# Two-layer graph network on 8192 nodes: high and low halves for every hop of the first seven columns, and degree sums shared between GpSimd and VectorE

**Profiler page.** The page is one execution under the profiler, slowest core; times in us unless marked ns, Lnnn a source line. Parts: engine busy times, 40 slices in busy tenths (PEclk is TensorE's granted clock), DMA queues, the critical chain, the costliest instruction groups (busy, mean ns, idle before and its releaser), DMA issues.

```text
span 2640.6 us, 26275 instructions
## 1 busy us (share of the span) xinstructions
PE 2542.8 (96%) x8362; PEld 1530.4 (58%) x8362; DVE 1728.7 (65%) x1903; ACT 1416.5 (54%) x1611; POOL 1961.6 (74%) x1649
## 2 busy tenths in 40 slices
PE   5999999999999999999999999999999999999997
PEld 3555655565566566655666566665656565666443
DVE  3776776577657766676657666575566565665776
ACT  3666675466556655575456644465444466444123
POOL 3777698669887888698877878778778688886132
PEclk9999999989999999999999999999999999999999
DMA  9999998979979998797789889897897987788997
GB/s 239 263 263 266 239 243 240 208 173 237 254 183 230 229 267 189 206 249 221 219 220 219 204 208 248 218 221 187 211 240 188 237 194 188 201 210 195 257 287 168
DMA packets 495025, 588.82 MB, mean 223 GB/s; under 512 B 18340, under 2 KB 453544, under 8 KB 494888
## 3 DMA queue, kind: packets, MB, share of 16 engines
q10 hardware_dynamic: 243040, 315.59, 46.6%
q1 hardware_dynamic: 251848, 271.55, 42.0%
HBM read 548.80 MB, written 38.27 MB: 222 GB/s over the span
## 4 chain that ended last, share of the span: by engine, by line
PE 58%; POOL 14%; issue 4%; DMA 1%; DVE 1%; SPq 1%; ACT 1%; DVEq 0%; POOLq 0%; ACTq 0%
PE acc L866 17%; PE hop_ps L896 16%; PE lg L847 13%; PE hop_ps L903 10%; POOL degp L469 6%; POOL degp L471 5%; DMA nat<-in_adj 1%; POOL adj_lo L475 1%; DVE stats L1048 0%; PE hop_ps L915 0%; PE hop_ps L926 0%; PE hop_ps L925 0%; DVEq L1049 0%; POOL rs L517 0%; POOL sd L515 0%
## 5 line engine op out<-in xcount | busy, mean ns | idle before, releaser
L1012 DVE TENSOR_TENSOR sq<-lg,sq 128x1024 f32<-128x1024 f32 x512 | 624.5, 1220 | 785.4 <-ACT lg L648 785.0
L847 PE MATMUL lg<-q_sb,k_sb 128*128 128x512 f32 x3072 | 993.1, 458 | 16.0 <-DVE sq L1012 15.2
L1005 DVE STREAM_TRANSPOSE adjT<-nat 128x1024 f32<-128x1024 f32 x800 | 960.0, 1223 | 40.0 <-DMA nat<-in_adj 35.8
L866 PE MATMUL acc<-sq,m_sb 128*128 128x512 f32 x2048 | 971.8, 597 | 0.0
L648 ACT ACTIVATE lg<-lg,small 128x1024 f32<-128x1024 f32 x512 | 555.2, 1084 | 694.3 <-PE lg L847 679.0
L847 PEld LDWEIGHTS lg<-q_sb,k_sb 128*128 128x128 f32 x3072 | 578.7, 189 | 359.6 <-issue 228.8
L469 POOL TENSOR_TENSOR degp<-degp,adjT 128x512 f32<-128x512 f32 x496 | 637.5, 1285 | 55.6 <-DVE adjT L1005 13.6
L475 POOL TENSOR_TENSOR adj_lo<-adjT,adj_hi 128x1024 fp32r<-128x1024 f32 x210 | 498.0, 2378 | 227.7 <-ACT adj_hi L655 227.4
L471 POOL TENSOR_TENSOR degp<-degp,adjT 128x512 f32<-128x512 f32 x496 | 636.6, 1283 | 38.9
L866 PEld LDWEIGHTS acc<-sq,m_sb 128*128 128x128 f32 x2048 | 388.8, 191 | 345.8 <-issue 311.0
L644 ACT ACTIVATE sq<-adjT 128x1024 f32<-128x1024 f32 x512 | 537.8, 1050 | 93.5 <-DVE adjT L1005 81.7
(11 more groups left out here) (101 smaller groups left out, 750.9 us busy)
## 6 DMA issues: line engine op xcount, KB each, us to landing
nat<-in_adj SPq DMA_DIRECT2D x400, 512.0 KB, 7.4
nat<-in_adj ACTq DMA_DIRECT2D x400, 512.0 KB, 10.0
k_sb<-k_split ACTq DMA_DIRECT2D x56, 1024.0 KB, 9.9
m_sb<-messages ACTq DMA_DIRECT2D x56, 512.0 KB, 11.4
y_s<-y_split SPq DMA_DIRECT2D x21, 512.0 KB, 11.9
k_split<-k_sb SPq DMA_DIRECT2D x8, 1024.0 KB, 8.5
q_split<-sT SPq DMA_DIRECT2D x14, 512.0 KB, 10.3
q_sb<-q_split ACTq DMA_DIRECT2D x14, 512.0 KB, 11.3
```

What stands on the lines that cost most here:

```text
L847: last = nc.tensor.matmul(lg[g % 2][:, bank(slot)], k_sb[j % 2][:, kp, tile_at(2 * t.v + slot)], q_sb[:, qp, bank(h)], start=(kp == 0 and ...
L866: last = nc.tensor.matmul(acc[:, bank(h)], m_sb[j % 2][:, tile_at(2 * t.v + slot)], sq[g % SQR][:, bank(slot)], start=(at in (0, V) and sl ...
L1005: nc.vector.transpose(adjT[t.n % RING][:, :].rearrange("p (k c s) -> p k c s", k=2, s=BLK), nat[ch.buf][:, :, 2 * t.v * BLK:(2 * t.v + 2) ...
L1012: nc.vector.tensor_tensor(sq[g % SQR][:, :], lg[g % 2][:, :], sq[g % SQR][:, :], ALU.mult).then_inc(gated, 1)
```

**Old kernel.**

| | before |
|---|---|
| median of 3 runs | 2638.58 us (2636.71 to 2640.69) |
| profiled execution, its own time | 2642.46 us |
| its span | 2640.6 us |
| granted TensorE clock, mean | 0.988 of full |
| busy PE / DVE / ACT / POOL | 2542.8 / 1728.7 / 1416.5 / 1961.6 us |
| moved by DMA | 588.82 MB, 223 GB/s |

**Computes.**

```
x, adj: (8192, 128), (8192, 8192) float32; adj is symmetric in where it is nonzero, not in value
messages = x @ W_msg + b_msg; q = messages @ W_q; k = messages @ W_k
gates = sigmoid(q @ k.T / sqrt(128) + gate_bias) * adj * adj
upd = relu(concat(x, gates @ messages) @ W_upd + b_upd)
x1 = layernorm(x + layernorm(upd) * ln_gamma + ln_beta)
a_hat = adj + I; d = rsqrt(sum(a_hat, axis=-1))
h = relu((a_hat * d[:, None] * d[None, :]) @ x1 @ W1 + b1)
out = layernorm(x1 + h)
```

**Change tried.** All four tiles of a chunk hop in split form now, in all hops but those of the tail; y is kept and loaded as a high and a low part only, over all its 1024 columns. The ring of transposed tiles goes from six buffers to five, the squares from four to three. Where a step has three hops, the third tile's high and low halves are made within the step and not the step before. In the last 0, 4, 5, 7, 8, 9, 11 and 10 of the 16 gate chunks of the eight ranges (54 chunks, 216 gate tiles) GpSimd adds nothing to the degrees; VectorE sums the rows of the chunk as loaded, a quarter before each transposition, and TensorE adds the totals with four small matmuls a range. ScalarE makes the high halves ahead of the square. At the start the gate bias is requested on the other queue, and the second half of chunks 1 to 3 is requested between the first operations. In the last stage the buffers for the rows are the degree and row buffers, used in place.

```diff
 
-RING = 6
+RING = 5
 SPLIT = 2
-SQR = 4
+SQR = 3
 LEAD = 3
 HOP_START = 30
 KEPT_BACK = 7
-SPLIT_V = (1, 3)
+SUMMED = (0, 4, 5, 7, 8, 9, 11, 10)
 NAT = 4
...
@@ -119,7 +119,7 @@
         t.hop = len(self.hops)
         if t.v == 0:
             self.visits.append(Visit(t.block, t.col, bank, t.hop, fused=not t.hop_only))
-        if t.v in SPLIT_V and not kept:
+        if not kept:
             t.split = len(self.splits)
             self.splits.append(t)
         self.hops.append(t)
...
@@ -203,9 +202,11 @@
         adj_hi = [sb(f"adj_hi{n}", [P, CW], F32R) for n in range(SPLIT)]
         adj_lo = [sb(f"adj_lo{n}", [P, CW], F32R) for n in range(SPLIT)]
         sT = sb("sT", [P, N])
-        y_f = [sb(f"y_f{n}", [P, CW // 2]) for n in range(3)]
-        y_s = [sb(f"y_s{n}", [P, 2, CW // 2], F32R) for n in range(3)]
+        y_s = [sb(f"y_s{n}", [P, 2, CW], F32R) for n in range(3)]
         degp = sb("degp", [P, CW])
+        slots = sb("slots", [P, 2, C, 6])
+        total = sb("total", [P, 2 * C])
+        pick = sb("pick", [P, 7 * BLK])
         agg_col = sb("agg_col", [P, CW])
         rows_sb, res_sb = sb("rows_sb", [P, CW]), sb("res_sb", [P, CW])
         ident = sb("ident", [P, P])
...
@@ -305,6 +302,15 @@
             c, off = divmod(step - PRO[name], 2 * V)
             return c + 1 if off == 0 and 0 <= c < NC - 1 else None
 
+        def in_slots(g):
+            return g % RANGE // V >= RANGE // V - SUMMED[g // RANGE]
+
+        def pool_sums(g):
+            return sum(not in_slots(n) for n in range(g))
+
+        def slots_used(rg, h):
+            return sum(q % 2 == h for q in range(RANGE // V - SUMMED[rg], RANGE // V))
+
         def visits_before(step):
             return sum(sum(t.v == V - 1 for t in h) for h in plan.hops_of[:step])
 
...
@@ -329,9 +334,7 @@
         def y_whole(t, slot):
             if t.col == NC - 1:
                 return y_rows[:, tile_at(2 * t.v + slot)]
-            if t.v in SPLIT_V:
-                return y_f[late][:, tile_at(t.v - 1 + slot)]
-            return y_f[y_of(t)][:, tile_at(t.v + slot)]
+            return m_sb[0][:, tile_at(2 * t.v + slot)]
 
         def last_use(f):
             rg, c = fused_loads[f]
...
@@ -465,9 +475,9 @@
                     pool.wait_ge(deg_ps, rg)
                     nc.gpsimd.tensor_tensor(to, first, second, ALU.add).then_inc(deg_done, 2)
                 else:
-                    pool.wait_ge(deg_done, 2 * g)
+                    pool.wait_ge(deg_done, 2 * n)
                     nc.gpsimd.tensor_tensor(to, to, first, ALU.add).then_inc(deg_done, 1)
-                    pool.wait_ge(deg_done, 2 * g + 1)
+                    pool.wait_ge(deg_done, 2 * n + 1)
                     nc.gpsimd.tensor_tensor(to, to, second, ALU.add).then_inc(deg_done, 1)
 
             def low(t):
...
@@ -552,12 +560,15 @@
                 if t.split >= 0:
                     low(t)
             for step in range(STEPS):
-                if step < GATES:
+                if step < GATES and not in_slots(step):
                     degree(step)
                 if (c := at_pro("qlo", step)) is not None:
                     q_lo(c)
+                for t in plan.hops_of[step][SPLIT:]:
+                    if t.split >= 0:
+                        low(t)
                 if step + 1 < STEPS:
-                    for t in plan.hops_of[step + 1]:
+                    for t in plan.hops_of[step + 1][:SPLIT]:
                         if t.split >= 0:
                             low(t)
                 if (c := at_mid("beta", step)) is not None:
...
@@ -692,14 +702,14 @@
             def y_high(c):
                 act.wait_ge(y_rd, 2 * (c + 1))
                 act.wait_ge(hop_done, hops_before(min((c + 1) * RANGE, GATES)))
-                act.wait_ge(y_kept, 2 * DMA * c)
-                nc.scalar.activation(pairs(y_f[2][:, :]), units(y_rows, 0), ACT.Copy)
-                nc.scalar.activation(pairs(y_s[2][:, 0, :]), units(y_rows, 1), ACT.Copy).then_inc(yhi_rd, 1)
+                act.wait_ge(y_kept, DMA * c)
+                nc.scalar.activation(y_s[2][:, 0, :], y_rows, ACT.Copy).then_inc(yhi_rd, 1)
 
             def scale_z(c):
                 act.wait_ge(z_ps, c + 1)
-                act.wait_ge(agg_done, GATES)
-                act.wait_ge(o_rd, max(0, c - 1))
+                act.wait_ge(deg_ps, NC)
+                act.wait_ge(x1_rd, 2 * NC)
+                act.wait_ge(out_done[c % 2], A * DMA * (c // 2))
                 for k in range(KT):
                     last = nc.scalar.activation(f_t[c % 2][:, tile_at(k)], lg[c % 2][:, tile_at(k)], ACT.Copy,
                                                 scale=dinv[:, c * KT + k:c * KT + k + 1])
...
@@ -724,10 +732,7 @@
             for dst, src in ((w_q, W_q), (w_k, W_k), (w_msg, W_msg)):
                 act.dma_start(dst[:, :], src).then_inc(first_in, DMA)
             act.dma_start(bm_col[:, :], b_msg.rearrange("(d o) -> d o", o=1)).then_inc(first_in, DMA)
-            act.dma_start(gb_col[:, :], gate_bias.rearrange("(a b) -> a b", b=1).to_broadcast([P, 1])
-                          ).then_inc(first_in, DMA)
-            for n in range(NAT):
-                load_chunk(act, n, (2, 3))
+            load_chunk(act, 0, (2, 3))
             act.wait_ge(made, 5)
             act.wait_ge(wt_ps, 1)
             nc.scalar.activation(in_h[7][:, 3 * D:5 * D], lg[1][:, 0:2 * D], ACT.Copy).then_inc(wt_rd, 1)
@@ -735,31 +740,40 @@
             nc.scalar.activation(w_g, lg[1][:, 0:D], ACT.Copy).then_inc(wg_rd, 1)
             m_columns(0)
             q_hi(0)
+            load_chunk(act, 1, (2, 3))
             k_hi(0)
+            load_chunk(act, 2, (2, 3))
             square(0)
+            load_chunk(act, 3, (2, 3))
+            act.wait_ge(const_in, 8 * DMA)
             for t in plan.hops_of[0]:
                 if t.split >= 0:
                     high(t)
             for step in range(STEPS):
                 if step < GATES:
                     sigmoid(step)
+                for t in plan.hops_of[step][SPLIT:]:
+                    if t.split >= 0:
+                        high(t)
+                    if t.hop_only:
+                        next_chunk(t)
                 if step + 1 < GATES and (step + 1) % RANGE == 0:
                     load_q((step + 1) // RANGE, 1)
                 if step + 1 < GATES - V and (step + 1 + V) % RANGE == 0:
                     load_q((step + 1 + V) // RANGE, 0)
                 if (step + 1) % (2 * V) == 0 and NC <= (j := (step + 1) // (2 * V) + 1) < NC * NC:
                     load_k(j)
+                if step + 1 < STEPS:
+                    for t in plan.hops_of[step + 1][:SPLIT]:
+                        if t.split >= 0:
+                            high(t)
+                        if t.hop_only:
+                            next_chunk(t)
                 if step + 1 < GATES:
                     square(step + 1)
                     next_chunk(gates[step + 1])
                 if step % (2 * V) == 2 and NC <= (j := step // (2 * V) + 1) < NC * NC:
                     load_m(j)
-                if step + 1 < STEPS:
-                    for t in plan.hops_of[step + 1]:
-                        if t.split >= 0:
-                            high(t)
-                        if t.hop_only:
-                            next_chunk(t)
                 if (c := at_pro("mt_rd", step)) is not None:
                     m_columns(c)
                 if (c := at_pro("qhi", step)) is not None:
...
@@ -900,12 +914,15 @@
                     hi, lo = adj_hi[t.split % SPLIT], adj_lo[t.split % SPLIT]
                     for slot in range(2):
                         for yp, half in ((0, hi), (0, lo), (1, hi)):
-                            last = nc.tensor.matmul(to, y_s[n][:, yp, tile_at(t.v - 1 + slot)], half[:, bank(slot)],
-                                                    start=False, stop=(t.v == V - 1 and slot == 1 and yp == 1))
+                            last = nc.tensor.matmul(to, y_s[n][:, yp, tile_at(2 * t.v + slot)], half[:, bank(slot)],
+                                                    start=(t.v == 0 and slot == 0 and yp == 0 and half is hi),
+                                                    stop=(t.v == V - 1 and slot == 1 and yp == 1))
                 last.then_inc(hop_done, 1)
 
             def degrees(c):
-                pe.wait_ge(deg_done, 2 * (c + 1) * RANGE)
+                pe.wait_ge(deg_done, 2 * pool_sums((c + 1) * RANGE))
+                if SUMMED[c]:
+                    pe.wait_ge(totalled, sum(n > 0 for n in SUMMED[:c + 1]))
                 pe.wait_ge(klo_rd, NC)
                 if c < NC - 1:
                     pe.wait_ge(added, visits_before((c + 1) * RANGE))
@@ -914,13 +931,16 @@
                 for k in range(KT):
                     last = nc.tensor.matmul(mid_ps(c)[:, k:k + 1], degp[:, tile_at(k)], ones[:, :],
                                             start=True, stop=True)
```

(94 more changed lines are left out.)

**After the run.** Slower: a run takes 10.7% more time than it did.

| | before | after |
|---|---|---|
| median | 2639.64 us (4 runs, 2636.71 to 2640.78) | 2919.12 us (4 runs, 2915.70 to 2924.43) |
| ratio, 95% interval | | 1.1073 (1.1054 to 1.1091) |
| profiled execution's span | 2640.6 us | 2919.1 us |
| granted TensorE clock, mean | 0.988 | 0.951 |

The kernel became 279 us slower. The page after: the busy line, and the groups and their columns as in the earlier trace rows.

What follows compares the result with a forecast made beforehand. The prediction took TensorE to bound the kernel where the change acts. From 2638.6 us it took 71 for cheaper hops, added 30 for waits and took 5 at the start: about 2592 us, range 2560 to 2628.

Steps and rivals of the forecast that it cites:

- TensorE bounds the kernel where the change acts.: Where the change acts: TensorE sets the pace, busy 96% of the span and 361 of the 370 us from 1680 to 2050.
- 0.34 us saved on each of 210 tiles: On TensorE at hops: a step with a split hop takes 4.48 us, not 4.82, so 71 us less over 210 tiles.
- The other engines by their sums.: Outside TensorE: GpSimd +499 and -555 us, ScalarE +221, VectorE some +264; by their sums none passes TensorE.
- 30 us given back, at the third hop of a step.: Sixth and seventh ranges: third hops wait some 2 us in about 20 steps for two buffer pairs; 30 us with shorter rings.
- The 28 us of waiting that the forecast started from: On TensorE before the change: about 28 us already waited for low halves, which every hop would now need.
- The start.: At the kernel's start: fewer requests ahead of the first weights and bias may save 5 us.
- The strongest way to slower, about 2665 us.: Some 250 hop steps: VectorE and GpSimd without slack, rings tying them to TensorE, 0.4 us waited each; chance of slower 0.09.

**Why the prediction was wrong.**

It forecast 2592 us, in 2560 to 2628; the time is 2919.12.

**The main cause.** Every hop but those of the tail behind the last gate now needs a high and a low half of its adj tile, and there are only two pairs of buffers for them. ScalarE works through its queue in order and can copy the next high half only when a hop has ended; its wait for that rose from 99.7 to 531.1 us. The square and the sigmoid stand behind that copy; on VectorE the gate product stands behind the sigmoid, and the addition of a finished visit behind the gate product; and the first hop of the next visit (the four hops that add up one block and column) waits for that addition, as other hops wait for the low halves. TensorE's wait for such additions ahead of a hop rose from 7 to 93 us, its wait for low halves from 20 to 97. With a third pair, and y loaded once to make room for it, the kernel took 2735.63 us, 183 less; the same loads left out with two pairs, and longer rings in the room, gave only 12. With every second tile back in plain fp32 and all else as changed it took 2677.44, 242 less.

**"TensorE bounds the kernel where the change acts."** True before (idle for 98 us of 2641), but it was carried over to the kernel after, where it is idle for 320 us. A share of 96% tells that nothing else was the limit, not that nothing else would become one.

**0.34 us saved on each of 210 tiles, since a split hop takes TensorE less time than a plain one.** It held: where nothing waits, a step with one split hop takes 4.48 us after the change, as it did before. By this price 71 us came off TensorE's work, and were given back many times over.

**The other engines by their sums.** Right, and of little use. The forecast had GpSimd at -56, ScalarE at +221, VectorE at up to +264 us; the trace has -43, +225 and +246. None is busy for more than 68% of the span. The limit is the latency between queues, which no sum shows.

**30 us given back, at the third hop of a step.** This is the step that failed. The forecast saw that two pairs of buffers make a third hop wait, and put 2 us on each of 20 steps (40 us, of which the sum then held 30, shorter rings included); those steps rose by 3.9 us each, 78 us. With every second tile back in plain fp32 they rose by 2.2 us (2.5 in the 12 whose third tile is still split), close to the forecast: the price of the third hop in itself was about right. But it took the pairs for a limit of that third hop alone. Steps of one hop rose by 0.87 us (80 us over 92 steps) and of two by 0.72 (96 us over 133), because ScalarE's copy for the next step waits for a hop of this step, and everything behind it in that queue waits too; a third pair took 0.61 and 0.48 us of that away again. Before the change a visit began with a tile in plain fp32, which needs no copy; now its first tile needs one as well, though no run shows what this adds by itself. The 28 us of waiting that the forecast started from were those of the weight loads, which overlap with matmuls; the matmuls waited 19.6 us. What breaks the chain elsewhere helps too: with the finished visit added ahead of the gate product the kernel took 2800.12 us, and with that and the third pair 2687.53.

**The clock.** It was left out of the forecast. The granted clock fell with TensorE's short waits: the mean went from 0.988 to 0.951, and the time at 1.2 GHz from 64 to 288 us. Half of the added 224, some 112 us, is an upper bound of what this cost by the work that could have been done in it at 2.4 GHz; TensorE's busy time rose by 57 us for 71 us less of work, 128 in all, so a small part of that rise is not the clock (the ends of matmuls are modelled in a trace). The lower level follows the waits: with a third pair the lower level was granted for 177 us, with half of the tiles plain for 100. The Trainium skill (TensorE: Matmul & The Clock Gate, What's actually happening) has TensorE's clock gated to 1.2 GHz when it has been idle and at 2.4 GHz when busy; the traces agree, with an fp32r matmul starting every 0.43 us right after such a wait and every 0.23 us in full flow.

**The start.** Forecast as -5 us. TensorE came to the product of its first weights 11 us sooner (13.14 for 24.29 us), then waited 10.57 us for the first gate product, and the first gate product started 2.5 us earlier.

**The strongest way to slower, about 2665 us.** This had some 250 steps with hops wait 0.4 us each. The kind was right, a wait at hop steps, but the 245 such steps rose by 254 us, 1.04 each, and the blame lay in part with the shorter rings. With the ring of six and four squares put back (in the room of y, which was loaded once) the kernel took 2907.54 us, 12 less. VectorE's row sums shortened to a thirty-second of their length took it to 2898.03, 21 less. Neither is the cause. Leaving all of this a chance of 0.09 was too little for a change that doubled the users of a resource with two slots.

**What stays open.** With the third pair and the addition ahead the kernel is still 1.0187 of the one before, with 71 us less of TensorE's work. Steps of three hops then take 8.16 us (7.15 before), with the third tile's halves made within the step. That order was not tried by itself, nor were four pairs. The change also moved ScalarE's copies of high halves from behind the square to ahead of it; no kernel with all hops split was run with the old order, so its share of the loss is not known. With the new order kept and half of the tiles plain, the kernel was 44 us slower than the one before.

**What to carry to other kernels.**

When a change lets more work pass through a small set of buffers, count for each queue what stands behind the instruction that waits for one of them, and follow it round to the bounding engine; the busy sums of the engines can all be right and the time wrong. Ask of a buffer used more than once a step whether its refill has to wait for a use in the same step, and whether that refill stands ahead of something urgent in an in-order queue. The Trainium skill (Perfetto Trace Analysis, Optimization Strategy) reads the same gap repeating on the engine that should be saturated as a possible lack of room for the next tile; here the trace agrees in the cause, with 313 waits of ScalarE for a hop and TensorE idle for 320 us, and a third pair gave back 183 us; TensorE's waits at the hops are not one gap repeating, but of many lengths up to 6.2 us.

**What the runs showed of the hardware that was not expected.**

Waits of about 2 us can go with a fall of TensorE's clock: after an idle time of 1.95 us its lower level was granted for 3.4 us, and its fp32r matmuls started 0.43 us apart. Over the kernel the lower level was granted 54 times, against 11 before; TensorE was idle for 1.9 us or more 68 times, so not every such wait goes with a fall. Where that happens, a stall on this engine costs more than its own length.
